# Warm-up matmuls, the first load of x, the last quad of batches, and one epsilon, in a graph-and-LSTM kernel

### Which function is being tuned?

```python
h = relu(einsum('ts,bsh->bth', adj, x @ Wg0 + bg0))
h = relu(einsum('ts,bsh->bth', adj, h @ Wg1 + bg1))
for p in range(1, 5):
    nw = 128 // p
    last = lstm_last(Wih[p-1], Whh[p-1], bih[p-1], bhh[p-1], h[:, :nw*p].reshape(-1, p, 128))
    h = h.at[:, arange(nw)*p + p - 1].set(last.reshape(128, nw, 128))
x = layernorm(x + h)
k = einsum('bjf,kfo->kbjo', x, W)
out = diag(adj) @ k[0] + triu(adj, 1) @ k[1] + tril(adj, -1) @ k[2] + bias
x = layernorm(x + out)
```

### Which lines change?

Eleven warm-up matmuls run where there were eight. The first 8 batches of x come in two loads of 4, each with a semaphore of its own, and the first graph product waits for the first, the product of batch 4 for the second. The stages a, rr, vv, ss, rb, o and st take a first batch and a count; all quads stay whole save the last of the last chunk, which goes in two pairs. The epsilon of the second norm is the value from which the sum of squares starts, where GpSimd added it in an instruction of its own. The order of the tokens of all engines is new throughout; the diff shows its first and last lines alone.

```diff
@@ -12,7 +12,7 @@
-WARM_UP = 8
+WARM_UP = 11
@@ -32,226 +32,228 @@
 ORDER = {
     "SP": """
-        ld/.adj xg/0.0 xg/0.1 ld/.bg ld/.w ld/.l1 ld/.2 xg/1.0 xg/1.1 ld/.3 ld/.4 ld/.post xt/0. xg/2.0 xg/2.1
...
-        st/6.08 st/6.88 st/7.04 st/7.44 st/7.84 st/7.c4
+        ld/.adj xf/0.0 xg/0.0 xg/0.1 ld/.bg ld/.w ld/.l1 ld/.2 xg/1.0 xg/1.1 ld/.3 ld/.4 ld/.post xt/0. xg/2.0
...
+        st/5.88 st/6.08 st/6.88 st/7.04 st/7.44 st/7.84 st/7.c2 st/7.e2
     """,
     "PE": """
-        gz/0.0:01 gz/0.1:23 b0/.:4 gh/0.0:01 gh/0.1:23 gy/0.0:01 b1/.:5 gy/0.1:23 gk/0.0:01 gz/1.0:45 gk/0.1:23
...
-        w/7.5:7 w/7.4:4 a/7.0:0 w/7.a:1 w/7.9:3 w/7.b:2 w/7.8:4 a/7.1:5 w/7.d:0 w/7.c:7 w/7.e:6 w/7.f:1 a/7.2:2
-        a/7.3:3
+        gz/0.0:01 gz/0.1:23 b0/.:4 gh/0.0:01 b1/.:5 gh/0.1:23 gy/0.0:01 gy/0.1:23 gk/0.0:01 gz/1.0:45 gk/0.1:23
...
+        a/7.44:7 w/7.d:2 w/7.e:4 w/7.c:6 w/7.f:3 a/7.84:7 a/7.c2:5 a/7.e2:4
     """,
...
-        vv/6.3 u/7.c4 ss/6.3 uh/7.c4 o/6.2 ul/7.c4 rr/7.0 vv/7.0 o/6.3 ss/7.0 rr/7.1 vv/7.1 ss/7.1 o/7.0 rr/7.2
-        vv/7.2 ss/7.2 rr/7.3 o/7.1 vv/7.3 o/7.2 ss/7.3 o/7.3
...
+        rr/7.c2 ss/7.84 o/7.44 vv/7.c2 rr/7.e2 ss/7.c2 o/7.84 vv/7.e2 ss/7.e2 o/7.c2 o/7.e2
     """,
     "POOL": """
...
-        rb/6.2 ra/7.42 ra/7.62 rb/6.3 ra/7.a2 ra/7.82 rb/7.0 ra/7.c2 ra/7.e2 rb/7.1 rb/7.2 rb/7.3
...
+        ra/7.c2 ra/7.e2 rb/7.44 rb/7.84 rb/7.c2 rb/7.e2
     """,
 }
@@ -400,6 +404,11 @@
+def pieces(kind, chunk, b0, n):
+
+    return [piece(kind, chunk, b) for b in range(b0, b0 + n)]
...
@@ -554,9 +563,12 @@
 
                         if at := fresh("gcn_sums", ("gz", c - 1, what)):
                             sp.wait_ge(S["gcn_sums"], at)
-                    b0 = c * CB + half * HALF
-                    sp.dma_start(xg[:, half * HALF:(half + 1) * HALF, :], x[:, b0:b0 + HALF, :]
-                                 ).then_inc(S[f"xg_loaded{half}"], 16)
+                    k0, k1 = half * HALF, (half + 1) * HALF
+                    if (c, half) == (0, 0):
+                        k0 = QUAD
+                    sp.dma_start(xg[:, k0:k1, :], x[:, c * CB + k0:c * CB + k1, :]).then_inc(S[f"xg_loaded{half}"], 16)
+                elif kind == "xf":
+                    sp.dma_start(xg[:, 0:QUAD, :], x[:, 0:QUAD, :]).then_inc(S["xg_first"], 16)
                 elif kind == "xt":
                     if c > 0:
 
@@ -566,7 +578,7 @@
                 elif kind == "st":
                     b0, nb = (int(d, 16) for d in what)
 
-                    if at := fresh("out_ready", *(("o", c, str(q)) for q in range(b0 // QUAD, (b0 + nb) // QUAD))):
+                    if at := fresh("out_ready", *pieces("o", c, b0, nb)):
                         sp.wait_ge(S["out_ready"], at)
                     sp.dma_start(out[:, c * CB + b0:c * CB + b0 + nb, :], v[:, b0:b0 + nb, :]
                                  ).then_inc(S[f"stored{b0 // QUAD}"], 16)
@@ -600,17 +612,13 @@
                     nc.gpsimd.tensor_tensor(out=rstd1[:, some], in0=ssq1[:, some], in1=minus_half[:, 0:nb],
                                             op=ALU.pow).then_inc(S["rstd1_ready"], 1)
                 elif kind == "rb":
-                    some = slice(QUAD * int(what), QUAD * (int(what) + 1))
-
+                    b0, nb = (int(d, 16) for d in what)
+                    some = slice(b0, b0 + nb)
                     (name,) = COUNT["ss", c, what]
 
                     if at := fresh(name, ("ss", c, what)):
                         pool.wait_ge(S[name], at)
-                    nc.gpsimd.tensor_scalar(ssq2[:, some], ssq2[:, some], EPS, None,
-                                            ALU.add).then_inc(S["var2_ready"], 1)
-                    if at := fresh("var2_ready", (kind, c, what)):
-                        pool.wait_ge(S["var2_ready"], at)
-                    nc.gpsimd.tensor_tensor(out=rstd2[:, some], in0=ssq2[:, some], in1=minus_half[:, :],
+                    nc.gpsimd.tensor_tensor(out=rstd2[:, some], in0=ssq2[:, some], in1=minus_half[:, 0:nb],
                                             op=ALU.pow).then_inc(S["rstd2_ready"], 1)
 
         @block.scalar
...
@@ -910,55 +918,55 @@
...
                 elif kind == "vv":
-                    q = int(what)
-                    some = slice(QUAD * q, QUAD * (q + 1))
+                    b0, nb = (int(d, 16) for d in what)
+                    some = slice(b0, b0 + nb)
 
                     if at := fresh("a_sums", ("a", c, what)):
                         dve.wait_ge(S["a_sums"], at)
-                    if at := fresh("r_ready", ("rr", c, what)):
+                    if at := fresh("r_ready", *pieces("rr", c, b0, nb)):
                         dve.wait_ge(S["r_ready"], at)
-                    sums = ps[:, BANKS["a", c, what][0], :].rearrange("t (b d) -> t b d", d=D)
+                    sums = ps[:, BANKS["a", c, what][0], 0:nb * D].rearrange("t (b d) -> t b d", d=D)
                     nc.vector.tensor_tensor(out=v[:, some, :], in0=sums, in1=v[:, some, :],
                                             op=ALU.add).then_inc(S["v_ready"], 1)
                 elif kind == "ss":
-                    q = int(what)
+                    b0, nb = (int(d, 16) for d in what)
 
                     if at := fresh("v_ready", ("vv", c, what)):
                         dve.wait_ge(S["v_ready"], at)
-                    for b in range(QUAD * q, QUAD * (q + 1)):
+                    for b in range(b0, b0 + nb):
                         last = nc.vector.tensor_tensor_reduce(out=junk_dve[:, b, :], in0=v[:, b, :], in1=v[:, b, :],
-                                                              scale=1.0 / D, scalar=0.0, op0=ALU.mult, op1=ALU.add,
+                                                              scale=1.0 / D, scalar=EPS, op0=ALU.mult, op1=ALU.add,
                                                               accum_out=ssq2[:, b:b + 1])
                     last.then_inc(S["ssq2_dve"], 1)
                 elif kind == "o":
-                    q = int(what)
-                    some = slice(QUAD * q, QUAD * (q + 1))
+                    b0, nb = (int(d, 16) for d in what)
+                    some = slice(b0, b0 + nb)
 
                     if at := fresh("rstd2_ready", ("rb", c, what)):
                         dve.wait_ge(S["rstd2_ready"], at)
                     nc.vector.tensor_tensor(out=v[:, some, :], in0=v[:, some, :],
-                                            in1=rstd2[:, some].unsqueeze(2).broadcast_to([T, QUAD, D]),
+                                            in1=rstd2[:, some].unsqueeze(2).broadcast_to([T, nb, D]),
                                             op=ALU.mult).then_inc(S["out_ready"], 1)
 
         @block.tensor
@@ -1013,7 +1021,10 @@
 
                         if at := fresh("adj_loaded", ("ld", None, "adj")):
                             pe.wait_ge(S["adj_loaded"], at)
-                        if at := fresh(f"xg_loaded{half}", ("xg", c, what)):
+                        if (c, half) == (0, 0):
+                            if at := fresh("xg_first", ("xf", 0, "0")):
+                                pe.wait_ge(S["xg_first"], at)
+                        elif at := fresh(f"xg_loaded{half}", ("xg", c, what)):
                             pe.wait_ge(S[f"xg_loaded{half}"], at)
                     elif kind == "gh":
 
@@ -1037,6 +1048,9 @@
                     else:
                         src, by = {"gz": (xg, adj_sb), "gy": (h1, wg1_sb), "gk": (zy, adj_sb)}[kind]
                         for j in range(HALF):
+                            if kind == "gz" and (c, half, j) == (0, 0, QUAD):
+                                if at := fresh("xg_loaded0", ("xg", c, what)):
+                                    pe.wait_ge(S["xg_loaded0"], at)
                             last = nc.tensor.matmul(gcn_bank(token)[:, j, :], src[:, half * HALF + j, :], by[:, :],
                                                     start=True, stop=True)
                     last.then_inc(S["gcn_sums"], 1)
@@ -1095,15 +1109,15 @@
                     nc.tensor.matmul(ps[:, bank, :], u_lo[:, b, :], hi, start=False,
                                      stop=True).then_inc(S["w_sums"], 1)
                 elif kind == "a":
-                    q = int(what)
-                    slot = quad_slot(c, q)
+                    b0, nb = (int(d, 16) for d in what)
+                    slot, at_slot = quad_slot(c, b0 // QUAD), slice(b0 % QUAD, b0 % QUAD + nb)
                     free(0)
 
-                    if at := fresh("g_ready", *(("ev", c, f"{b:x}") for b in range(QUAD * q, QUAD * (q + 1)))):
+                    if at := fresh("g_ready", *(("ev", c, f"{b:x}") for b in range(b0, b0 + nb))):
                         pe.wait_ge(S["g_ready"], at)
-                    o = ps[:, BANKS[token][0], :].rearrange("t (b d) -> t b d", d=D)
-                    nc.tensor.matmul(o, adj3[:, 1, :], gs[:, slot, :, 2, :], start=True, stop=False)
```

(131 more changed lines are left out.)

284 lines of the change are left out of this document (84 added, 200 removed).

### What did one profiled run look like?

One profiled execution on the slowest core, in us unless ns is written; L12 is line 12 of the kernel. 1 busy time (PEld: TensorE's weight loads), 2 busy tenths in 40 slices (PEclk: granted clock), 3 DMA queues, 4 the chain that ended last, 5 costly groups with the idle time before them and its releaser, 6 DMA issues.

```text
span 725.9 us, 10443 instructions
## 1 busy us (share of the span) xinstructions
PE 712.8 (98%) x3734; PEld 452.0 (62%) x3734; DVE 605.3 (83%) x1213; ACT 519.0 (71%) x1072; POOL 114.6 (16%) x139
## 2 busy tenths in 40 slices
PE   8999999999999999999999999999999999999995
PEld 6866755686455756667646755686657556545662
DVE  3797776798887998997779798797889998879997
ACT  2866675679767686958677786758558977667884
POOL 0000000003000100411003110020114300014575
PEclk9999999999999999999999999999999999999997
DMA  7310110020000100021100100010020010000302
GB/s 228 139 30 1 30 30 0 1 90 28 30 0 1 62 27 29 30 88 30 30 0 31 30 30 0 1 59 1 29 88 30 29 60 1 1 30 0 115 30 87
DMA packets 8403, 28.27 MB, mean 39 GB/s; under 512 B 1184, under 2 KB 2080, under 8 KB 7328
## 3 DMA queue, kind: packets, MB, share of 16 engines
q1 hardware_dynamic: 8352, 27.61, 11.2%
HBM read 19.22 MB, written 8.39 MB: 38 GB/s over the span
## 4 chain that ended last, share of the span: by engine, by line
PE 93%; ACT 3%; POOL 2%; DMA 1%; DVE 1%; issue 0%; POOLq 0%; ACTq 0%; SPq 0%
PE ps L1066 14%; PE ps L1067 13%; PE ps L1068 13%; PE ps L1040 12%; PE ps L1080 7%; PE ps L1081 7%; PE ps L1082 7%; PE ps L1035 4%; PE ps L1093 3%; PE ps L1095 3%; PE ps L1105 3%; PE ps L1106 3%; ACT room L699 2%; PE ps L1094 2%; POOL rstd L600 1%; ACT junk_act L684 1%
## 5 line engine op out<-in xcount | busy, mean ns | idle before, releaser
L667 ACT ACTIVATE gate<-ps,gate_bias 128x512 f32<-128x512 f32 (+1 forms) x504 | 293.2, 642 | 96.9 <-PE ps L1082 83.9
L1066 PE MATMUL ps<-h_hi,wih_hi 128*128 128x512 f16 (+1 forms) x408 | 142.1, 348 | 0.0
L1067 PE MATMUL ps<-h_lo,wih_hi 128*128 128x512 f16 (+1 forms) x408 | 141.8, 348 | 0.0
L1068 PE MATMUL ps<-h_hi,wih_lo 128*128 128x512 f16 (+1 forms) x408 | 141.8, 348 | 0.0
L600 POOL TENSOR_TENSOR rstd<-ssq,minus_half 128x2 f32<-128x2 f32 x64 | 57.7, 910 | 432.0 <-ACT junk_act L684 431.6
L676 ACT ACTIVATE gate<-cell 128x512 f32<-128x512 f32 (+1 forms) x144 | 83.9, 588 | 31.4 <-DVE cell L831 27.4
L1080 PE MATMUL ps<-prev_hi,whh_hi 128*128 128x512 f16 (+1 forms) x288 | 99.9, 347 | 0.0
L1081 PE MATMUL ps<-prev_lo,whh_hi 128*128 128x512 f16 (+1 forms) x288 | 99.8, 347 | 0.0
L1082 PE MATMUL ps<-prev_hi,whh_lo 128*128 128x512 f16 (+1 forms) x288 | 99.8, 347 | 0.0
L699 ACT ACTIVATE room<-ps,rstd 128x512 f32<-128x512 f32 x128 | 79.9, 695 | 14.8 <-POOL rstd L600 14.5
L803 DVE TENSOR_TENSOR gate<-gate 128x512 f32<-128x512 f32 (+1 forms) x72 | 43.7, 607 | 35.6 <-ACT gate L667 35.4
(11 more groups left out here) (86 smaller groups left out, 1220.4 us busy)
## 6 DMA issues: line engine op xcount, KB each, us to landing
xg<-x SPq DMA_DIRECT2D x16, 512.0 KB, 3.5
xt<-x_lanes SPq DMA_DIRECT2D x8, 1024.0 KB, 4.9
out<-v SPq DMA_DIRECT2D x14, 512.0 KB, 2.6
room<-w_ih SPq DMA_DIRECT2D x4, 256.0 KB, 4.4
out<-v SPq DMA_DIRECT2D x4, 256.0 KB, 2.0
room<-w_hh SPq DMA_DIRECT2D x3, 256.0 KB, 5.7
wl_sb<-w_l SPq DMA_DIRECT2D x1, 192.0 KB, 5.6
bg_rows<-bg SPq DMA_DIRECT2D x2, 64.0 KB, 4.5
```

Source lines behind the costliest of these rows:

```text
L667: nc.scalar.activation(gate[c % STREAMS][slot_of(unit)][:, g, 0:w], ps[:, BANKS["x", c, unit][j], 0:w], ACT.Tanh if g == GG else ACT.Sigmo ...
L1066: nc.tensor.matmul(o, w_hi[:, g, :], x_hi, start=True, stop=False)
L1067: nc.tensor.matmul(o, w_hi[:, g, :], x_lo, start=False, stop=False)
L1068: last = nc.tensor.matmul(o, w_lo[:, g, :], x_hi, start=False, stop=s == 0)
```

### How fast was the old version?

| what | value |
|---|---|
| time, median of 3 runs | 725.99 us (724.4 to 729.21) |
| the profiled execution's own time | 727.58 us |
| its span in the profile | 725.9 us |
| TensorE busy | 712.8 us, 98% of the span |
| VectorE busy | 605.3 us, 83% |
| ScalarE busy | 519.0 us, 71% |
| GpSimd busy | 114.6 us, 16% |
| share of TensorE in the chain of work that ended last | 93% |

### What happened to the run time?

Run time stayed within half a per cent, up by 0.24%.

The change made the kernel slightly slower: 727.73 us in the median of 10 runs (726.78 to 728.25) against 725.35 us (724.4 to 729.21), a ratio over the runs of 1.0024 with a 95% interval of 1.0013 to 1.0035 (the two medians by themselves are 2.38 us, 0.33%, apart). The profiled execution took 727.84 us, with a span of 726.1 us.

The account below looks back on a forecast made before the run. TensorE was taken to bound the kernel, so only the two ends could give time: 726.0 - 2.2 (start) - 3.2 (end) = 720.6 us, with a range of 717 to 725.

Parts of the forecast that it names:

- the middle: Between 200 and 450 us TensorE is busy for 249.78 of 250.00 us; the new order can at best keep it.
- the start: Warm-ups, idle gap and first 32 products: up to 0.78 + 2.28 = 3.06 us to be had, counted as 2.2.
- the end: Last quad's chain: passes halve (1.43 us), GpSimd add (0.3), earlier scaling (0.60), half-width work (0.9); together 3.2 us.
- the strongest way to the other side: Long middle: TensorE waits of 10 to 20 ns per gate group, some 15 us, about 735 us; slower by over 1%: 0.05.
- The epsilon: In the last quad's chain: GpSimd's add of 0.23 us vanishes with its hand-over, about 0.3 us saved.

Follow-up runs that it names:

- the three edits on the order of before: Eleven warm-ups with x's first half in two loads, last quad in pairs, epsilon in the sum, on the kernel before's token order: 724.83 us against 726.24, ratio 0.998.
- the start alone: Only eleven warm-ups and x's first half in two loads, on the kernel before with its order of tokens: 726.39 us against 726.24, ratio 1.0001.

### Why was the prediction wrong?

The main cause is the new order of the engines' tokens, which makes the middle of the kernel longer. With the three edits on the order of before the kernel took 0.998 of before's time (0.9967 to 0.9993); with the order changed too, 1.0024 (1.0013 to 1.0035); with the new order and none of the edits, 1.0123 (1.0082 to 1.0164). The order makes the middle, from the first product of the LSTM's gates to the last product of the second graph layer, 690.05 us long where the old order with the same edits has 686.94. All engines' orders changed together, so which token costs isn't shown.

The forecast was 720.6 us with a range from 717 to 725, and 727.73 was measured. Set against a second profile of the kernel before, whose execution took 725.84 us, near the median, with a span of 724.1, the span of 726.1 after the change comes about so: the start +0.58 us (gates at 23.89 instead of 23.31), the middle +3.18 (690.05 instead of 686.87), the end -1.76 (12.16 instead of 13.92), together +2.00.

- **The middle was given no price.** This is the step that failed first: the prediction said that the new order could at best keep the middle, named small waits there as the strongest way to the other side (15 us), and then put nothing for it into the sum. TensorE being 98% busy was read as if any order would keep it so. It was so for the old order, which has 1.8 to 3.0 us idle in 687 to 688 us, by four profiles; the new one has 4.10 in 690. Some 3.0 us of that are waits for ScalarE's evictions of the second graph layer (it moves TensorE's sums out and scales them), which in turn wait for GpSimd's power of the first norm; the old order waits for such evictions too, for 2.0 us before the change. TensorE's busy time for the same products is 0.6 to 1.0 us longer as well. With a multiplication of about half the power's time in its place (474 ns instead of 967) the middle fell by 3.25 us on the new order and by 1.52 on the old, so the power's time accounts for 1.73 of the 3.11 us, by one profile of each. In the repeated runs the gap between the two orders fell from 0.44% to 0.20%, or about half, which agrees. Of the other 1.38, one wait of 0.7 us is for VectorE to empty a bank, a place for TensorE's results; the rest stays open.
- **The start was priced at 2.2 us and is worth nothing that can be measured** (the start alone: 1.0001, 0.9987 to 1.0015). The term had three errors. It counted as a loss that more warm-ups would cure the 2.28 us by which the first 32 products ran slow behind a gap of 0.78 us; a second profile of the unchanged kernel has the gap (0.75 us) and runs the 32 products in 3.81 us instead of 6.18. The slow pace comes and goes between executions, and one profile can't show that. The gap itself was filled more than saved: behind eleven warm-ups the first product started at 5.90 us after the change (5.12 to 5.91 in five profiles), behind eight at 5.58 to 5.64 in three. And an earlier end of these products doesn't carry through: after the change VectorE stood for 1.99 us in its fixed queue behind the weights of p = 3, and the gates began 0.73 us earlier than in the first profile and 0.58 later than in the second.
- **The end was priced at 3.2 us and gave about 1.7** (13.76 or 13.92 us to 12.16 from the last product of the second graph layer on). The mechanism was right: TensorE's two passes over the last quad, of 1.15 and 1.72 us, and GpSimd's add of 0.23 left the chain. But the 1.72 us were priced as the quad's width, and the granted clock was 0.50 there (1.2 GHz). With the new order and none of the edits the clock stayed at 1.00 through the same two passes, also behind an idle stretch (1.99 us), and they took 1.98 us together; so about 0.9 of the 2.87 us was the clock, which no edit here was meant to change. After the change it was 1.00 and a pair's two passes took 1.13. No run shows what decides when it falls. And the prediction took the last pair's chain by itself, where VectorE does both pairs and the last whole quads in one queue, which waits for no other engine from 717.05 to 721.05 us. The 0.60 us scaling of an earlier quad, which was to leave the chain, is still in it. In the same stretch the three edits on the old order gave 0.7 to 0.9 us (13.05).
- **The epsilon was counted at the end alone.** Taking GpSimd's add of it away changes nothing in the middle that shows on the old order. On the new order with all three edits undone the middle is 695.36 us, 5.31 more, and of the three only the epsilon changes instructions there. So a part of what the order costs is hidden behind this gain: with the order alone the cost is 1.23%.

That the order costs and the edits don't is shown, and so is that about half of the cost comes through the power. That the 5.31 us are the epsilon's is argued, and that VectorE lengthens the power is argued from the traces alone (below).

### What carries over to other kernels?

A fixed order that keeps the busiest engine almost without gaps can be worth more than the edits that made one reorder it (here 0.44% lost against 0.2% gained): run the edit on the old order and the new order without the edit before the two are judged as one. Look in a new order for tokens that need a bank or a value shortly after another engine's chain makes it, and count that chain at its longest, not its shortest. An opening that differs between executions needs two profiles before it is priced, and the granted clock of a row is read before its length is priced.

### What did the runs show of the hardware that was not expected?

**The pace of the first matmuls varies between executions of one kernel.** The same 32 products after the same eight warm-ups and almost the same gap (0.78 and 0.75 us) took 6.18 and 3.81 us. Windows of the first profile of the kernel before and then of its second (TensorE's busy time and instructions are first, its granted clock third from the end):

```profile
9.60:10.60 1.00, 1.00 (x6) 1.00 (x6) 0.39 (x1) 0.81 (x1) 0.00 (x0) 1.00 0.66 80
10.60:11.60 1.00, 1.00 (x11) 1.00 (x10) 0.00 (x0) 0.00 (x0) 0.00 (x0) 1.00 0.48 160
```

```profile
6.60:7.60 1.00, 1.00 (x11) 1.00 (x11) 0.00 (x0) 0.00 (x0) 0.00 (x0) 1.00 1.08 322
```

The clock reads 1.00 in all three, but the first row's isn't a measurement. The trace's own records of the granted clock begin 10.59 us into the first profile's span and 5.05 us into the second's, and the view counts time without a record as 1.00. In the first profile the products start 0.213 us apart up to 10.4 us and 0.111 us apart from 10.6 on, so the pace doubles where the record begins. In all eight profiles of this case the matmuls ahead of the first record (4.30 to 10.59 us) run at half the pace of those behind it. Half the pace would be the lower level, 1.2 GHz, though no record says so. The Trainium skill, TensorE: Matmul & The Clock Gate, Part 1, says that the number of slow matmuls at the start changes from run to run of the same kernel; these profiles agree.

**GpSimd's power on 128x2 elements isn't of one length.** It takes 0.7 us at its shortest and 0.97 in the mean after the change, and the two around 513 us took 3.37 together, the first of them 2.70. GpSimd, VectorE and ScalarE in the timeline of the kernel after at that place, and TensorE's wait behind them:

```profile
512.83 0.68 DVE L855 TENSOR_TENSOR gate<-gate 128x512 f32<-128x512 f32 x1
512.84 3.37 POOL L612 TENSOR_TENSOR rstd<-ssq,minus_half 128x2 f32<-128x2 f32 x2 [4.60 <-ACT junk_act L692]
...
513.43 1.22 DVE L917 TENSOR_TENSOR u_lo<-xt,u_hi 128x1024 fp32r<-128x1024 f32 x1
...
515.57 1.84 ACT L707 ACTIVATE room<-ps,rstd 128x512 f32<-128x512 f32 x3 [2.46 <-POOL rstd L612]
...
516.40 0.38 PE L1080 MATMUL ps<-h_hi,wih_hi 128*128 128x512 f16 x1 [0.75 <-ACT room L707]
```

The first power starts with a VectorE instruction that reads two tiles, the next one reads two as well, and the eviction that waits for the power starts 2.7 us later; TensorE then stands for 0.75 us. The Trainium skill, SBUF — State Buffer, "Who interferes with whom", says that a VectorE instruction with two inputs in SBUF contends with a GpSimd instruction that reads SBUF, and calls the shared ports an exclusive lock. The trace agrees: the three powers of this shape that overlap no such VectorE instruction took 0.69 to 0.70 us, and the longest overlapped them for 2.45 of its 2.70 us. But no run took VectorE's instructions away, so it isn't shown that they are what lengthens the power.
